# Idle products from the kernel's start, tokens kept by ScalarE, split folds and a new order of layer 0's steps

**Trace summary.** The page is one execution under the profiler, slowest core; times in us unless marked ns, Lnnn a source line. Parts: engine busy times, 40 slices in busy tenths (PEclk is TensorE's granted clock), DMA queues, the critical chain, the costliest instruction groups (busy, mean ns, idle before and its releaser), DMA issues.

```text
span 200.0 us, 3495 instructions; the slowest of 8 cores (195.5 to 200.0 us)
## 1 busy us (share of the span) xinstructions
PE 179.0 (89%) x1261; PEld 143.8 (72%) x1261; DVE 157.0 (78%) x349; ACT 107.2 (54%) x214; POOL 100.1 (50%) x154
## 2 busy tenths in 40 slices
PE   0399999998999999999998798999999799997591
PEld 0398987897799888877996687877767588753130
DVE  1657768999988997988536479999999999857933
ACT  0083585277658691610022745698899966974000
POOL 8012799306111210069123970059999889859400
PEclk9999969999999999999859999999999999999769
DMA  5998000000000000000000000000008960000004
GB/s 156 287 316 257 23 2 2 3 0 3 3 3 0 3 0 2 0 0 0 3 0 0 0 0 3 0 0 2 0 0 173 203 123 0 0 3 2 0 0 157
DMA packets 2467, 8.65 MB, mean 43 GB/s; under 512 B 361, under 2 KB 510, under 8 KB 2450
## 3 DMA queue, kind: packets, MB, share of 16 engines
q1 hardware_dynamic: 2450, 8.43, 15.8%
HBM read 5.17 MB, written 0.79 MB: 30 GB/s over the span
## 4 chain that ended last, share of the span: by engine, by line
PE 59%; DVE 15%; issue 7%; ACT 7%; DMA 6%; POOL 2%; SPq 1%; DVEq 0%; ACTq 0%; POOLq 0%
PE bank L577 51%; DMA first_constants<-in_first 3%; DMA v_edges<-v_upper 3%; DVE wv L1295 3%; PE bank L654 2%; DVE scores L1355 2%; DVE mx L1353 2%; POOL image L561 2%; PE bank L862 1%; DVE V L431 1%; PE bank L720 1%; PE bank L640 1%; DVE kT L1347 1%; DVE hp_vector L1603 1%; DVE hp_vector L1606 1%
## 5 line engine op out<-in xcount | busy, mean ns | idle before, releaser
L577 PE MATMUL bank<-first_constants 128*128 128x128 f32 x108 | 19.8, 355 | 8.1 <-DMA first_constants<-in_first 8.1
L577 PEld LDWEIGHTS bank<-first_constants 128*128 128x128 f32 x108 | 18.2, 262 | 8.3 <-DMA first_constants<-in_first 8.1
L511 POOL TENSOR_TENSOR rs<-ve,neg_half 128x2 f32<-128x2 f32 x12 | 8.5, 706 | 27.3 <-DVE ve L1276 26.9
L561 POOL TENSOR_TENSOR image<-image,h 128x512 f32<-128x512 f32 x8 | 10.2, 1298 | 13.7 <-ACT h L1151 13.7
L1516 DVE SCALAR_TENSOR_TENSOR bank<-vt_padded,first_constants,bank 128x512 f32<-128x512 f32 x23 | 15.5, 739 | 0.0
L568 POOL TENSOR_TENSOR hp_tail<-hp_tail,hp 128x512 f32<-128x512 f32 x11 | 14.4, 1308 | 1.6
L568 POOL TENSOR_TENSOR hp_tail<-hp_tail,h 128x512 f32<-128x512 f32 x10 | 13.5, 1352 | 3.1 <-ACT h L1180 2.0
L577 PE MATMUL bank<-v_edges,diag_hp_edges 128*128 128x512 f32 x48 | 14.5, 431 | 0.0
L520 POOL TENSOR_TENSOR diag_v<-first_constants,tap_weights 128x128 fp32r<-128x128 f32 x36 | 12.9, 394 | 0.0
L1071 ACT ACTIVATE hid<-bank,bias 128x512 f32<-128x512 f32 x12 | 8.1, 685 | 8.3 <-PE bank L577 8.1
L1495 DVE SCALAR_TENSOR_TENSOR image<-raw,first_constants,image 128x512 f32<-128x512 f32 x16 | 11.1, 760 | 0.0
(11 more groups left out here) (283 smaller groups left out, 543.2 us busy)
## 6 DMA issues: line engine op xcount, KB each, us to landing
late_constants<-in_late SPq DMA_DIRECT2D x1, 996.0 KB
w_in<-in_w SPq DMA_DIRECT2D x1, 768.0 KB, 10.2
wqkv_in<-in_wqkv SPq DMA_DIRECT2D x1, 704.0 KB, 8.1
wl_in<-in_wl SPq DMA_DIRECT2D x1, 640.0 KB, 13.4
v_edges<-v_upper SPq DMA_DIRECT2D x2, 315.0 KB, 5.4
v_edges<-v_lower SPq DMA_DIRECT2D x2, 315.0 KB, 5.8
v_edges<-v_upper SPq DMA_DIRECT2D x2, 288.0 KB, 3.9
v_edges<-v_lower SPq DMA_DIRECT2D x2, 288.0 KB, 5.8
```

What stands on the lines that cost most here:

```text
L511: chain.done(gp.tensor_tensor(rs[:, h, own], ve[:, h, own], neg_half[:, own], ALU.pow))
L561: gp.tensor_tensor(dst, dst, image(products[n % RING]), ALU.add).then_inc(taps_kq, 1)
L577: return pe.matmul(dst, lhsT, rhs, start=start, stop=stop, skip_group_check=True)
```

**Old kernel.**

| | before |
|---|---|
| median of 3 runs | 202.16 us (201.69 to 203.75) |
| the profiled execution | 201.79 us, its slowest core's span 200.0 us |
| busy share of the span | PE 89%, PEld 72%, DVE 78%, ACT 54%, POOL 50% |
| the chain that ended last, by engine | PE 59%, DVE 15%, issue 7%, ACT 7%, DMA 6%, POOL 2% |
| first constants landed | 8.05 us |
| group norm of layer 1 starts on TensorE | about 97 us |

**Computes.**

```python
x = x + L0(gn(x))   # shifted 8x8-window attention, then an MLP
x = x + L1(gn(x))   # channel attention with depthwise convolutions
# L0, for one image of 192 channels, 32x32 pixels:
win = layernorm(windows(roll(tokens, -4, -4)))         # 16 windows of 64 tokens
q, k, v = split(win @ qkv_w + qkv_b)                   # 8 heads of 24
out = softmax(q * HEAD_DIM ** -0.5 @ k.T) @ v
xh = roll_back(out @ proj_w + proj_b) + tokens
h = gelu(layernorm(xh) @ mlp_w1 + mlp_b1) @ mlp_w2 + mlp_b2
```

**Modification.** Twelve products of 128x512 on a tile that VectorE sets to 1.0 run before the wait for the first constants, and the idle products in front of later steps get other counts (of the key that stands twice in the table, the second value, 4, holds). ScalarE copies the tokens of "in" to gtok instead of VectorE, makes an Exp of one column at the start, and leaves wv's upper part for its step list. The fold of q and k is cut in two, that of wl in two. The lower part of wq comes before the group norm is done, that of wk after "bk 0". The means are scaled after the variances, with a semaphore of their own. The three step lists and the pairs of S are new.

```diff
-KEEP_CLOCK = {("gn", 0): 2, ("in", 0, 0): 4, ("bk", 0, 0): 9, ("gn", 1): 10, ("in2", 0, 0): 10,
+KEEP_CLOCK = {("fold", "q"): 8, ("in", 0, 0): 20, ("in", 1, 0): 2, ("bk", 0, 0): 12,
+              ("fold", "q"): 4, ("gn", 1): 10, ("in2", 0, 0): 10,
               ("bkl", 0, 0): 5, ("proj", Q0, 0): 6, ("proj", VT, 0): 8}
+FILLERS = 12
+FOLD_WL = (range(0, 2), range(2, 5))
...
-PE_STEPS = [("fold", "qk"), ("in", 0), ("in", 1), ("bk", 0), ("fold", "v"), ("fold", "w1", 0), ("bk", 1), ("k", 0, 0),
-            ("k", 0, 1), ("q", 0, 0), ("q", 0, 1), ("k", 1, 0), ("S", 0, 3), ("S", 0, 2), ("k", 1, 1), ("S", 0, 0),
...
+PE_STEPS = [("in", 0), ("fold", "v"), ("fold", "k"), ("in", 1), ("bk", 0), ("fold", "q"), ("fold", "w1", 0),
+            ("q", 0, 0), ("k", 0, 1), ("k", 0, 0), ("q", 0, 1), ("bk", 1), ("S", 0, 3), ("S", 0, 0), ("S", 0, 2),
...
-ACT_STEPS = [("in", 0), ("bk", 0), ("in", 1), ("bk", 1), ("upper", "w1"), ("qk", 0), ("upper", "wl"), ("S", 0, 3),
...
+ACT_STEPS = [("upper", "wv"), ("upper", "w1"), ("in", 0), ("bk", 0), ("in", 1), ("qk", 0), ("bk", 1), ("v", 0),
...
-DVE_STEPS = [("fold", "qk"), ("lower", "wq"), ("lower", "wk"), ("in", 0), ("in", 1), ("bk", 0), ("fold", "w1", 0),
-             ("fold", "v"), ("bk", 1), ("qk", 0), ("lower", "wv"), ("S", 0, 3), ("qk", 1), ("S", 0, 0), ("S", 0, 2),
...
+DVE_STEPS = [("in", 0), ("fold", "v"), ("fold", "k"), ("in", 1), ("bk", 0), ("lower", "wk"), ("fold", "q"), ("qk", 0),
+             ("fold", "w1", 0), ("lower", "wv"), ("bk", 1), ("S", 0, 0), ("S", 0, 3), ("S", 0, 1), ("S", 0, 2),
...
-                    to_channels("bk", h, nrm, lambda j: ps.wait_taken(pe, ("in", h, j)))
+                    to_channels("bk", h, nrm, lambda j: pe.wait_ge(tokens_ready, 2 * h + j + 1))
...
+            pe.wait_ge(s_filler, 1)
+            for _ in range(FILLERS):
+                mm(ps.bank(("gn", 0))[:, :], filler[:, 0:128], filler[:, :])
             pe.wait_ge(c_first, 16)
             group_sums(0)
...
-                        act.wait_ge(kept, 2 * h + j + 1)
-                        normalise(ps.wait_full(act, use), nrm, h, j).then_inc(ps.freed(use), 1)
+                        normalise(ps.wait_full(act, use), nrm, h, j).then_inc(tokens_ready, 1)
+                    for j in range(2):
+                        bank = ps.bank(("in", h, j))
+                        copy(gtok[:, h, 2 * j:2 * j + 2, :], bank[:, 0:2 * C].rearrange("p (b c) -> p b c", b=2)).then_inc(ps.freed(("in", h, j)), 1)
...
+            act.wait_ge(s_zero, 1)
+            act.activation(table_probe[:, 1:2], neg_half[:, 0:1], ACT.Exp)
             act.wait_ge(c_first, 16)
-            for what in ("wq", "wk", "wv"):
+            for what in ("wq", "wk"):
                 upper_weights(what)
...
-                if keep:
-                    for j in range(2):
-                        bank = ps.bank((kind, h, j))
-                        dve.tensor_copy(gtok[:, h, 2 * j:2 * j + 2, :], bank[:, 0:2 * C].rearrange("p (b c) -> p b c", b=2)).then_inc(kept, 1)
...
+            dve.memset(filler[:, :], 1.0).then_inc(s_filler, 1)
             group_stats(0)
...
             group_scales(0)
+            lower_weights("wq")
             dve.wait_ge(gn_done, 1)
```

More of the change, by code:

```diff
@@ L101, in rolled_pieces @@
     return [(r0, r1, row, c0, c1, col) for r0, r1, row in rows for c0, c1, col in ((0, W - SHIFT, SHIFT), (W - SHIFT, W, 0))]
-PE_STEPS = [("fold", "qk"), ("in", 0), ("in", 1), ("bk", 0), ("fold", "v"), ("fold", "w1", 0), ("bk", 1), ("k", 0, 0),
[6 rows of a table removed]
-            ("hid", 0, 2), ("hid", 0, 3), ("hid", 0, 4), ("hid", 0, 5), ("bk2", 1), ("out", 0, 0), ("hid", 1, 0),
-            ("hid", 1, 1), ("hid", 1, 2), ("hid", 1, 3), ("hid", 1, 4), ("hid", 1, 5), ("out", 0, 1), ("out", 1, 1),
-            ("out", 1, 0), ("fold", "wl")]
@@ L116 @@
-ACT_STEPS = [("in", 0), ("bk", 0), ("in", 1), ("bk", 1), ("upper", "w1"), ("qk", 0), ("upper", "wl"), ("S", 0, 3),
[4 rows of a table removed]
-             ("hid", 0, 2), ("hid", 0, 3), ("xh", 1, 1), ("hid", 0, 4), ("hid", 0, 5), ("bk2", 1), ("hid", 1, 0),
-             ("hid", 1, 1), ("hid", 1, 2), ("hid", 1, 3), ("hid", 1, 4), ("hid", 1, 5)]
-DVE_STEPS = [("fold", "qk"), ("lower", "wq"), ("lower", "wk"), ("in", 0), ("in", 1), ("bk", 0), ("fold", "w1", 0),
[4 rows of a table removed]
-             ("hid", 0, 2), ("hid", 0, 3), ("hid", 0, 4), ("hid", 0, 5), ("bk2", 1), ("out", 0, 0), ("hid", 1, 0),
-             ("hid", 1, 1), ("hid", 1, 2), ("hid", 1, 3), ("hid", 1, 4), ("hid", 1, 5), ("out", 0, 1), ("out", 1, 1),
-             ("out", 1, 0), ("fold", "wl")]
@@ L132 @@
-S_PAIRS = {(0, 0): 1, (0, 3): 2, (1, 2): 0, (1, 3): 1}
+PE_STEPS = [("in", 0), ("fold", "v"), ("fold", "k"), ("in", 1), ("bk", 0), ("fold", "q"), ("fold", "w1", 0),
[6 rows of a table added]
+            ("xh", 1, 1), ("hid", 0, 0), ("hid", 0, 1), ("hid", 0, 2), ("hid", 0, 3), ("hid", 0, 4), ("bk2", 1),
+            ("hid", 0, 5), ("out", 0, 0), ("hid", 1, 0), ("hid", 1, 1), ("hid", 1, 2), ("hid", 1, 3), ("hid", 1, 4),
+            ("hid", 1, 5), ("out", 0, 1), ("out", 1, 1), ("out", 1, 0), ("fold", "wl", 1)]
+ACT_STEPS = [("upper", "wv"), ("upper", "w1"), ("in", 0), ("bk", 0), ("in", 1), ("qk", 0), ("bk", 1), ("v", 0),
[4 rows of a table added]
+             ("xh", 1, 1), ("hid", 0, 2), ("hid", 0, 3), ("hid", 0, 4), ("bk2", 1), ("hid", 0, 5), ("probe", 0),
+             ("hid", 1, 0), ("hid", 1, 1), ("hid", 1, 2), ("hid", 1, 3), ("hid", 1, 4), ("hid", 1, 5)]
@@ L133 @@
+DVE_STEPS = [("in", 0), ("fold", "v"), ("fold", "k"), ("in", 1), ("bk", 0), ("lower", "wk"), ("fold", "q"), ("qk", 0),
[4 rows of a table added]
+             ("hid", 0, 0), ("hid", 0, 1), ("hid", 0, 2), ("hid", 0, 3), ("hid", 0, 4), ("hid", 0, 5), ("bk2", 1),
+             ("out", 0, 0), ("hid", 1, 0), ("hid", 1, 1), ("hid", 1, 2), ("hid", 1, 3), ("hid", 1, 4), ("hid", 1, 5),
+             ("out", 0, 1), ("out", 1, 1), ("out", 1, 0), ("fold", "wl", 1)]
+S_PAIRS = {(0, 2): 1, (0, 3): 0, (1, 0): 2, (1, 1): 3}
 LAST_QKV = [step for step in PE_STEPS if step[0] in ("q", "k", "v")][-1]
@@ L235, in swin_and_channel_attention @@
         shifts = sb("tail_shifts", [128, 3])
+        filler = sb("filler", [128, HT])
         gst_n = sb("gst_n", [128, 2, 3, 6])
@@ L357, in swin_and_channel_attention @@
         s_zero = sem("zeros_set")
+        s_filler = sem("filler_set")
         s_zero1 = sem("layer1_zeros_set")
@@ L364, in swin_and_channel_attention @@
         s_gl = sem("q_scale_ready")
-        kept = sem("tokens_kept")
+        tokens_ready = sem("tokens_at_hand")
         s_w2 = sem("w2_split")
@@ L378, in swin_and_channel_attention @@
         ln_ready = sem("ln_ready")
-        var_ready = sem("variances_ready")
+        var_ready, means_ready = sem("variances_ready"), sem("means_ready")
         nrm_ready = sem("tokens_normalised")
@@ L504, in group_scales, with layer_scales @@
                 gp.tensor_tensor(gnb[:, :], gnm[:, :], grs[:, :], ALU.mult).then_inc(gn_done, 1)
-            def layer_scales(n, h):
+            def layer_scales(n, h, layer=0):
                 for j in range(2):
@@ L512, in layer_scales @@
                     chain.wait()
+                    gp.wait_ge(means_ready, n + j - 1 - layer)
                     gp.tensor_tensor(nb[:, h, own], nm[:, h, own], rs[:, h, own], ALU.mult).then_inc(ln_ready, 1)
@@ L549, in _ @@
                     gp.memset(raw[t][:, 1:RP - 1, 0:RP:RP - 1], 0.0).then_inc(s_zero1, 1)
-                layer_scales(11 + 2 * h, h)
+                layer_scales(11 + 2 * h, h, 1)
             diagonals(de, V_HPE, 8, s_de, ident2[:, :])
@@ L577, in mm, with claim @@
                 return pe.matmul(dst, lhsT, rhs, start=start, stop=stop, skip_group_check=True)
+            def claim(use):
+                bank = ps.claim(pe, use)
+                for _ in range(KEEP_CLOCK.get(use, 0)):
+                    mm(bank[:, 0:128], ident, ident)
+                return bank
             def fold(step):
-                bank, what = ps.claim(pe, step), step[1]
+                bank, what = claim(step), step[1]
                 e1, e2, el = ((vec[:, v:v + 1], shifts[:, n:n + 1]) for n, v in enumerate((V_E1, V_E2, V_EL)))
@@ L588, in fold @@
                 whole = slice(0, 128)
-                if what == "qk":
+                if what in ("q", "k"):
                     pe.wait_ge(s_shifts, 2)
@@ L592, in fold @@
                     for j in range(2):
-                        cols = slice(128 * j, 128 * j + 128)
-                        column(whole, j, wq_in, cols, e1)
-                        last = column(whole, 2 + j, wk_in, cols, e1)
+                        last = column(whole, j, {"q": wq_in, "k": wk_in}[what], slice(128 * j, 128 * j + 128), e1)
                 if what == "v":
@@ L604, in fold @@
                     pe.wait_ge(c_wl, 16)
-                    for t in PROJ:
+                    for t in FOLD_WL[step[2]]:
                         last = column(whole, t, wl_in, slice(128 * t, 128 * t + 128), el)
```

(24 more changed lines are left out.)

**Estimate beforehand.** VectorE's waits from 31 to 53 us were taken to set the end. First scores +10 us, less about 2 for copies and 1 for the fold, gave net about +8: 210 us, between 201 and 217; slower 0.74.

**After the run.** The kernel now needs 1.2% more time.

The kernel after takes 204.91 us (median of 4 runs, lowest 204.69), the kernel before 202.49 us beside it: ratio 1.0121, 95% interval 1.0088 to 1.0153. It is slower by about 2.4 us; 7.8 us had been forecast. One of the four runs fell in a slower state that any kernel can meet (222.94 us, with a lower clock on one die), and every ratio here is of runs in the faster state.

A forecast was written before the change was run, and what follows sets the result against it.

The forecast's parts named there:

- The term for the idle products: At the start: the twelve products take 13 us at the least, end near 14 us, and delay by 3 us.
- the wait of wk's split for GpSimd: VectorE behind "bk 0": wk waits out nearly all of 12.9 us; k at about 40 us, first scores +10.
- that wv then goes free: On VectorE after wk's wait: the split of wv no longer waits for GpSimd's diagonals, which gives back 4.5 us.
- about 3 us to be gained from the copies and the folds: About 2 us less for the tokens' copies and 1 us less in the split wl fold at the end.
- The sum itself: First scores near 47 us instead of 37.3 (+10), less about 2 and 1 us: net about +8 us.
- The other side: GpSimd's stream lets wk through, idle products end early at the fast clock: about 198 us; chance of faster 0.18.

**Why the forecast had the right side and the wrong size.**

**The main cause: twelve idle products are too many.** On the slowest core they ran from 1.46 to 13.69 us, while the group statistics that TensorE's next real products need were ready at 9.70 us. TensorE works its list off in order, so the group sums waited 4.0 us behind work that nobody uses, and the first tokens came 3 us later on all eight cores (18.7 to 20.2 us against 15.9 to 17.0). Run with seven instead of twelve, the changed kernel took 202.82 us, a ratio of 1.0010 to the kernel before (0.9990 to 1.0031): the loss of 1.2% is gone with that one number. The other way round, the kernel before with only these twelve products put in front took 204.67 us against 202.37 (ratio 1.0098, 1.0050 to 1.0145).

**The term for the idle products held.** The forecast counted 13 us at the least for the twelve, an end near 14 us, and 3 us of delay after what the warm clock gives back. Measured: 12.2 us, an end at 13.69 us, and first tokens 3.1 us later (19.05 against 15.93). The "at the least" was a little too dear, since it priced a product at the fast pace at 1.1 us and the last ten took 8.69 us, 0.87 each. The warm pace is worth something: with no idle product at the start the kernel took 205.26 us (ratio 1.0154, 1.0079 to 1.0228), and the 40 idle records ahead of the first tokens 7.23 us instead of 4.71.

**The step that failed: the wait of wk's split for GpSimd.** The forecast had it hold every k product until about 40 us and, with the 3 us of the start, make the first scores 10 us late. It reasoned from one operation of the kernel before, a half of wv that took 4,920 ns and ended as GpSimd's stream of 36 diagonals did. From that it had wk, moved into that stream, wait out nearly all of 12.9 us. In the kernel after wk came 3.6 us into the stream and its two halves took 1.17 us together, 0.62 each where 0.48 is the time without GpSimd. The k products started at 32.80 us, and the first scores were 5.1 us late. With the split of wk put back where it was, the kernel was not faster but slower, 206.73 us: its new place cost nothing. What was wrong was to take one case of waiting for a rule of the whole stream. In all runs and on all cores, each of the 96 halves of wk or wv that came in the first 5.9 us of the stream passed, in 0.80 us at most. Of the 56 first halves of wv that came 6.6 us or later, 41 waited until the stream's end and 15 passed. The Trainium skill, in "SBUF — State Buffer", sections "Who interferes with whom" and "SBUF: two separate sides", says that a VectorE operation with two SBUF inputs and a GpSimd operation that reads SBUF share a port, and that the one that is first holds it for its whole instruction. The passing of wk, 0.14 us longer per half, agrees; the waits of wv, up to 6.54 us where one diagonal takes about 0.4, span many GpSimd instructions, and there the measurement decides.

**A second step missed: that wv then goes free, which was to give back 4.5 us.** On the slowest core wv met the stream's late part again, at 38.21 us, and its split took 2.61 us where it had taken 5.25, so 2.6 us came back. On five of the eight cores it passed.

**The third: about 3 us to be gained from the copies and the folds.** The tokens were normalised 5.1 us after the first transposes of "in" started (19.05 to 24.15), against 6.1 us before (15.93 to 22.06), so 1.0 us of the forecast 2 was gained there. But idle products took it back again: the twelve in front of "bk" ran until 27.50 us, 3.4 us after the tokens were there. They can't simply be dropped: with two instead of twelve the transposes came 2.6 us earlier, but on seven of eight cores wv still waited until GpSimd's stream ended, TensorE fell idle, its granted clock was 0.50 on the slowest core when work came, and the kernel took 206.90 us. On the one core where wv passed, the span was 196.3 us against 202.1 to 205.3. At the end of layer 0 about 1.0 us was gained, as forecast for the split fold (4.8 us late at the group norm's last variance, 107.36 against 102.53, 3.8 us late at the tokens behind it): before, the ten idle products ahead of these tokens ran at the slow pace, 4.09 us with a granted clock of 0.50, after at the fast one, 2.48 us with 1.00. Whether the split fold is why the clock held was not tried.

**The sum itself does not close.** Ten us less 2 for the copies and 1 for the fold is 7, where "about 8" was written; and k 12.3 us late less the 4.5 given back puts the first scores near 45 us, not 47. Both are small beside the wait that did not come.

**The other side.** The forecast named as its strongest rival that GpSimd's stream lets wk through, and 198 us if the idle products also end early. The first half came true, the second did not: they ended at 13.69 us. That the side was right is due to the smaller of the two costs in the sum, the 3 us of the start; the larger did not occur. On the slowest core the true sum is 3.1 us for the tokens, about 2 us more up to the first scores (5.1), 0.3 gained up to the group norm and 1.0 behind it, so 3.8 us where layer 1's tokens start, of which the medians keep 2.4.

What stays open: why late in the stream some operations wait and others pass, and how much the new order, the copies and the folds would each gain, since no run takes them one by one. wv's split moved early, to a place where it passed on all cores, left the time at 204.93 us; on its two slowest cores the clock was low for longer at 190 us, but that this is where the gain went is argued from traces, not shown.

**What to carry to other kernels.**

Idle products that warm TensorE have a right number: they should end where the first real operand is ready, for ahead of a fixed order each product too many delays everything behind it (five of them 3.2 us here). Read both times from several traces: on the slowest cores of these runs the statistics were ready anywhere between 8.0 and 10.0 us. Before moving an operation away from a wait, or earlier, ask what sets the end of the wait: the wait for the end of another engine's stream only grows when its start moves forward, and what idles meanwhile can lose its clock. One long instance of an operation is one case. Look at the same operation on every core before making a rule of it: the slowest core's trace, read alone, shows the waits and hides the cores on which the same operation passed.

**What the runs showed of the hardware that was not expected.**

**VectorE's two-input operations against GpSimd's back-to-back stream.** Each line is a first half of a split on the slowest core, or on core 3 where it says so; the end is counted from the end of GpSimd's stream.

| kernel | operation | after the stream's start, us | took, us | its end against the stream's end |
|---|---|---|---|---|
| two products before "bk" | wv | 7.2 | 6.29 | +0.22 us |
| before | wv | 8.2 | 4.92 | +0.22 us |
| before, with twelve idle products | wv | 8.2 | 4.95 | +0.22 us |
| wk at its old place | wv | 10.1 | 3.06 | +0.22 us |
| seven idle products | wv | 10.3 | 3.22 | +0.22 us |
| none at the start | wv | 10.3 | 3.18 | +0.22 us |
| after | wv | 11.2 | 2.28 | +0.21 us |
| after | wk | 3.6 | 0.62 | -9.0 us |
| wv early | wv | 4.7 | 0.55 | -8.2 us |
| two products before "bk", core 3 | wv | 7.0 | 0.43 | -6.1 us |
| after, core 3 | wv | 10.2 | 0.47 | -2.9 us |

Seven waits of different length end 0.2 us behind the stream, and so do all 41 of the eight cores (0.21 to 0.23 us). The stream changes after its 18th of 36 operations from one block of diagonals to another, 6.4 to 7.0 us in; every half that came in the first 5.9 us passed, and every wait began at 6.6 us or later, but that this change is the cause was not tried. The place does not decide alone. With seven idle products wv came 10.3 us into the stream on six cores; on three it waited 3.2 us, and on three it passed in 0.66 to 0.72 us. In the three kernels in which no such split ran early in the stream, all 24 waited; in the four in which wk did, 17 of 32.

**The pace at the start.** Of the 24 idle records of after, 4 fall in the first stretch and 13 in the next (columns: length, then busy us and records of TensorE, its weight loads, VectorE, ScalarE and GpSimd, granted clock, DMA share, GB/s).

```profile
0.00:5.00 5.00, 3.54 (x4) 1.51 (x5) 0.48 (x1) 1.49 (x2) 4.30 (x11) 1.00 0.57 133
5.00:10.00 5.00, 5.00 (x13) 2.34 (x12) 3.36 (x12) 0.00 (x0) 0.14 (x1) 1.00 1.00 262
```

So 0.88 us a record for the first four, and 0.43 us for the other 20, which end 8.69 us later, while the granted clock is shown as 1.00 in both: in this stretch the column does not tell the pace, and the records have to be read. The Trainium skill, in "TensorE: Matmul & The Clock Gate", section "What's actually happening", has half the clock as the state from which activity releases TensorE; the two paces, a factor of two apart, agree.
